# Linear-attention block: statistics and out_W's split moved into the prologue, a second buffer for exp(q), and a gated out_W for the last two batches

## What was changed

The statistics of batches 2 and 3 stand on VectorE ahead of split_x(1), their moments on ScalarE ahead of mask_rec(0), and power_x(3) ahead of the loop. out_W's high and low part are made ahead of the loop. exp(q) has two buffers, by the parity of the batch. For the last two batches, 6 and 7, GpSimd multiplies out_W's columns by the gate (wg_f), ScalarE and GpSimd split the product into a high and a low part, and the last two projections use these parts; the multiplication of their output by the gate is gone, and batch 6 is finished by one addition on VectorE (finish_next), where it had a product there and an addition on GpSimd. residual(b) stands one iteration earlier for b = 0 to 4.

```diff
@@ -49,6 +49,10 @@
         w_f = {n: sb(f"w{n}_f", [P, C, D]) for n in "qkv"}
         w_hi = {n: sb(f"w{n}_hi", [P, C, D], F32R) for n in "qkvo"}
         w_lo = {n: sb(f"w{n}_lo", [P, C, D], F32R) for n in "qkvo"}
+
+        wg_f = {n: sb(f"wg{n}_f", [P, C, D]) for n in (B - 2, B - 1)}
+        w_hi.update({n: sb(f"wg{n}_hi", [P, C, D], F32R) for n in (B - 2, B - 1)})
+        w_lo.update({n: sb(f"wg{n}_lo", [P, C, D], F32R) for n in (B - 2, B - 1)})
         emb_sb = sb("emb_sb", [P, C, 2 * D])
         NV = 2 * B + 14
         vec = sb("vec", [P, NV])
@@ -96,7 +100,7 @@
         ek_tok = sb("ek_tok", [P, T, D])
         qmax = sb("qmax", [P, T, HEADS])
         q_sh = sb("q_sh", [P, T, D])
-        eq = sb("eq", [P, C, N])
+        eq = sb("eq", [P, 2, C, N])
         v_tok = sb("v_tok", [P, T, D])
         ctx_bd = sb("ctx_bd", [P, C, HC, W])
         qrec = sb("qrec", [P, T, HEADS])
@@ -163,8 +167,9 @@
         res_done, stored = sem("res_done"), sem("stored")
         last_done, last_stored = sem("last_done"), sem("last_stored")
         full_done = sem("full_done")
+        wg_f_done, wg_hi_done, wg_lo_done = sem("wg_f_done"), sem("wg_hi_done"), sem("wg_lo_done")
         yhat_l_done = sem("yhat_l_done")
-        ve_l_done, rstd_l_done, gated_done = sem("ve_l_done"), sem("rstd_l_done"), sem("gated_done")
+        ve_l_done, rstd_l_done, next_done = sem("ve_l_done"), sem("rstd_l_done"), sem("next_done")
         silu_done = sem("silu_done")
 
         x_dram = x.rearrange("b (p t) d -> p b t d", t=T)
@@ -192,7 +197,10 @@
                          cond.rearrange("b d -> (b d)").partition_broadcast(P)).then_inc(gate_in, 16)
             sp.dma_start(outb_bc[:, :], out_b.partition_broadcast(P)).then_inc(gate_in, 16)
             for b in range(L):
-                sp.wait_ge(res_done, b + 1)
+                if b < L - 1:
+                    sp.wait_ge(res_done, b + 1)
+                else:
+                    sp.wait_ge(next_done, 1)
                 sp.dma_start(out_dram[:, b, :, :], x_all[:, b, :, :]).then_inc(stored, 16)
             sp.wait_ge(stored, 16 * L)
 
@@ -371,7 +379,7 @@
                     pe.wait_ge(y_done, L)
                 for t in range(T):
                     for h in range(C):
-                        ins = mm(ps_y[:, t, h * HC * W:(h + 1) * HC * W], eq[:, h, t * P:(t + 1) * P],
+                        ins = mm(ps_y[:, t, h * HC * W:(h + 1) * HC * W], eq[:, b % 2, h, t * P:(t + 1) * P],
                                  ctx_bd[:, h, :, :], start=True, stop=True)
                     if t == T - 1 or b == L:
                         ins.then_inc(y_mm, 1)
@@ -394,10 +402,12 @@
                 if b == 0:
                     pe.wait_ge(w_hi_done["o"], 1)
                     pe.wait_ge(w_lo_done["o"], 1)
+                if b == L - 1:
+                    pe.wait_ge(wg_lo_done, 2)
                 for t in tiles:
                     toks = slice(t * P, (t + 1) * P)
                     ins = project_tok(out_bank[b][:, t, :], lambda c: s_hi[:, b, c, toks],
-                                      lambda c: s_lo[:, b, c, toks], "o")
+                                      lambda c: s_lo[:, b, c, toks], b if b == L - 1 else "o")
                 if T - 1 in tiles:
                     ins.then_inc(o_mm, 1)
 
@@ -412,7 +422,7 @@
                 pe.wait_ge(s_lo_done, L + t + 1)
                 toks = slice(t * P, (t + 1) * P)
                 project_tok(out_last[t], lambda c: s_hi[:, L, c, toks],
-                            lambda c: s_lo[:, L, c, toks], "o").then_inc(o_mm, 1)
+                            lambda c: s_lo[:, L, c, toks], L).then_inc(o_mm, 1)
 
             pe.wait_ge(ones_done, 1)
             keep_busy(7)
@@ -628,14 +638,18 @@
                 dve.tensor_tensor(s_lo[:, L, :, toks], yt_last[t][:, :, toks],
                                   s_hi[:, L, :, toks].bitcast(F32), ALU.subtract).then_inc(s_lo_done, 1)
 
+
+            def finish_next():
+                dve.wait_ge(o_mm, L)
+                dve.wait_ge(xres_done, L)
+                dve.tensor_tensor(x_all[:, L - 1, :, :], out_bank[L - 1][:, :, :], x_all[:, L - 1, :, :],
+                                  ALU.add).then_inc(next_done, 1)
+
             def finish_last(t):
                 dve.wait_ge(o_mm, L + t + 1)
-                dve.tensor_tensor(out_last[t], out_last[t], gate_bc[:, L, :], ALU.mult).then_inc(gated_done, 1)
-                dve.wait_ge(gated_done, t + 1)
                 if t == 0:
                     dve.wait_ge(xres_done, B)
-                dve.tensor_tensor(x_all[:, L, t, :], out_last[t], x_all[:, L, t, :],
-                                  ALU.add).then_inc(last_done, 1)
+                dve.tensor_tensor(x_all[:, L, t, :], out_last[t], x_all[:, L, t, :], ALU.add).then_inc(last_done, 1)
 
             stats_x(0)
             dve.wait_ge(vec_in, 16)
@@ -658,11 +672,12 @@
             weight_lo("v")
             k_max(0)
             weight_lo("q")
+            stats_x(2)
+            stats_x(3)
             split_x(1)
             q_max(0)
             q_shift(0)
             k_reciprocal(0)
-            stats_x(2)
             dve.wait_ge(emb_mm, 1)
             dve.scalar_tensor_tensor(out=emb_o[:, :, :],
                                      in0=ps_s[:, 0, 0:2 * C * B].rearrange("p (j b) -> p j b", b=B), scalar=0.5,
@@ -680,7 +695,6 @@
                                       sng_v.unsqueeze(2).to_broadcast([P, C, B]), ALU.mult).then_inc(affine_done, 1)
                     dve.tensor_tensor(shift_h[:, :, :], scale_h[:, :, :],
                                       snb_v.unsqueeze(2).to_broadcast([P, C, B]), ALU.mult).then_inc(emb_h_done, 1)
-                    stats_x(3)
                     dve.wait_ge(emb_h_done, 2)
                     dve.scalar_tensor_tensor(out=h_bias[:, :, :].rearrange("p b c -> p c b"),
                                              in0=emb_o[:, C:2 * C, :], scalar=0.5, in1=shift_h[:, :, :],
@@ -723,7 +737,7 @@
             split_s_last(0)
             gate_o(L - 2)
             split_s_last(1)
-            gate_o(L - 1)
+            finish_next()
             finish_last(0)
             finish_last(1)
 
@@ -788,9 +802,9 @@
 
             def exp_q(b):
                 act.wait_ge(qt_mm, b + 1)
-                if b >= 1:
-                    act.wait_ge(y_mm, b)
-                nc.scalar.activation(eq[:, :, :], ps_x[:, :, :], ACT.Exp).then_inc(eq_done, 1)
+                if b >= 2:
+                    act.wait_ge(y_mm, b - 1)
+                nc.scalar.activation(eq[:, b % 2, :, :], ps_x[:, :, :], ACT.Exp).then_inc(eq_done, 1)
 
             def tanh_h(b):
                 act.wait_ge(yt_mm, b + 1)
@@ -851,16 +865,17 @@
             copy_v(0)
             hi_x(1)
             copy_ek(0)
+            moments_x(2)
+            moments_x(3)
+            act.wait_ge(w_in["o"], 16)
+            nc.scalar.activation(w_hi["o"][:, :, :], w_raw["o"][:, :, :], ACT.Identity).then_inc(w_hi_done["o"], 1)
             mask_rec(0)
-            moments_x(2)
 
             for b in range(1, L):
                 if b >= 3:
                     hi_s(b - 3)
                 exp_q(b - 1)
                 exp_k(b)
-                if b == 1:
-                    moments_x(3)
                 hi_x(b + 1)
                 if b + 3 < B:
                     moments_x(b + 3)
@@ -872,10 +887,10 @@
                 moments_y(b - 1)
                 if b >= 2:
                     half_h(b - 2)
-                else:
-                    act.wait_ge(w_in["o"], 16)
-                    nc.scalar.activation(w_hi["o"][:, :, :], w_raw["o"][:, :, :],
-                                         ACT.Identity).then_inc(w_hi_done["o"], 1)
+                if b in (2, 3):
+                    act.wait_ge(wg_f_done, b - 1)
+                    nc.scalar.activation(w_hi[L - 3 + b][:, :, :], wg_f[L - 3 + b][:, :, :],
+                                         ACT.Identity).then_inc(wg_hi_done, 1)
                 if b == 2:
                     act.wait_ge(affine_done, 2)
                     nc.scalar.activation(h_full[:, :, :], h_scale[:, L - 2:B, :], ACT.Identity,
@@ -966,8 +981,18 @@
                 nc.gpsimd.tensor_tensor(x_all[:, b, :, :], o_g[:, b % 4, :, :], x_all[:, b, :, :],
                                         ALU.add).then_inc(res_done, 1)
 
-
-            res_at = {2: (0,), 3: (1,), 4: (2,), 5: (3, 4), 6: (5, 6)}
+            def gated_weight(b):
+                nc.gpsimd.tensor_tensor(wg_f[b][:, :, :], w_raw["o"][:, :, :],
+                                        gate_bc[:, b, :].unsqueeze(1).to_broadcast([P, C, D]),
+                                        ALU.mult).then_inc(wg_f_done, 1)
+
+            def gated_weight_lo(b):
+                pool.wait_ge(wg_hi_done, b - (L - 2))
+                nc.gpsimd.tensor_tensor(w_lo[b][:, :, :], wg_f[b][:, :, :], w_hi[b][:, :, :].bitcast(F32),
+                                        ALU.subtract).then_inc(wg_lo_done, 1)
+
+
```

(16 more changed lines are left out.)

## The program it belongs to

```python
def reference(x, emb, gate, ...):                 # x (8, 256, 256); emb = gate = cond (8, 1, 256)
    xn = layer_norm(x, norm_g, norm_b)
    q, k, v = (heads(xn @ W + b) for W, b in ((Wq, bq), (Wk, bk), (Wv, bv)))
    q = softmax(q, axis=-1)                       # over the 16 channels of a head
    k = softmax(k, axis=1)                        # over the 256 tokens
    ctx = einsum('bnhd,bnhl->bhdl', k, v)
    y = einsum('bnhd,bhdl->bnhl', q, ctx).reshape(B, T, D)
    scale, shift = split(silu(emb) @ emb_W + emb_b, 2, axis=-1)
    h = layer_norm(y, sn_g, sn_b) * (1.0 + scale) + shift
    return x + gate * (silu(h) @ out_W + out_b)
```

## The kernel as it stood

| what | value |
|---|---|
| time, median of 3 (lowest to highest) | 96.29 us (96.25 to 96.58) |
| the profiled execution: time, span | 96.37 us, 94.6 us |
| PE busy | 86.5 us, 91% |
| PEld busy | 83.4 us, 88% |
| DVE busy | 69.6 us, 74% |
| ACT busy | 55.1 us, 58% |
| POOL busy | 59.4 us, 63% |
| granted TensorE clock | full in every slice |

### Profiler output for the unedited kernel

How to read it: one execution, slowest core, us unless ns; L and a number is a source line. 1 busy time by engine, 2 the same in 40 slices (tenths; PEclk the granted TensorE clock), 3 DMA queues, 4 the chain that set the end, 5 groups by cost and what they waited for, 6 DMA issues and landing times.

```text
span 94.6 us, 2070 instructions
## 1 busy us (share of the span) xinstructions
PE 86.5 (91%) x690; PEld 83.4 (88%) x690; DVE 69.6 (74%) x178; ACT 55.1 (58%) x153; POOL 59.4 (63%) x103
## 2 busy tenths in 40 slices
PE   5999999995999799999999999999999958999930
PEld 5977799994999699999999999999999847999920
DVE  0537891798797289889979978596868644999870
ACT  2405347256856667996797694758466439429300
POOL 6440083028909997399479759999969500688980
PEclk9999999999999999999999999999999999999999
DMA  2999996000000000000000000002000200000566
GB/s 43 297 325 337 387 419 249 0 7 0 0 3 0 7 3 0 0 3 0 0 7 0 0 0 0 7 0 111 0 0 0 111 0 7 7 0 0 222 233 210
DMA packets 4188, 7.09 MB, mean 75 GB/s; under 512 B 465, under 2 KB 1873, under 8 KB 4050
## 3 DMA queue, kind: packets, MB, share of 16 engines
q1 hardware_dynamic: 3744, 6.69, 19.9%
q10 hardware_dynamic: 434, 0.28, 1.0%
HBM read 4.87 MB, written 2.10 MB: 74 GB/s over the span
## 4 chain that ended last, share of the span: by engine, by line
PE 56%; POOL 21%; issue 14%; DVE 2%; POOLq 1%; ACT 1%; ACTq 0%
POOL x_all L966 6%; PE ps_y L374 5%; PE ps_y L361 4%; PE ps_v L291 4%; PE ps_x L230 4%; PE ps_v L295 4%; PE ps_k L217 4%; PE ps_v L293 4%; POOL yhat L948 3%; PE ps_s L387 3%; PE ps_q L295 3%; PE ps_q L291 2%; PE ps_q L293 2%; POOL xhat L921 2%; PE ps_t L331 2%
## 5 line engine op out<-in xcount | busy, mean ns | idle before, releaser
L911 POOL TENSOR_TENSOR rstd<-ve,minus_half 128x2 f32<-128x2 f32 x8 | 5.6, 697 | 12.3 <-ACT nm L766 12.0
L921 POOL TENSOR_SCALAR xhat<-x_all,rstd,nmr 128x256 f32<-128x256 f32 x14 | 8.1, 586 | 5.2 <-PE ps_x L230 4.8
L959 POOL TENSOR_TENSOR x_all<-x_all,gob 128x512 f32<-128x512 f32 x8 | 10.2, 1281 | 0.6
L507 DVE SCALAR_TENSOR_TENSOR xt_lo<-ps_x,xt_hi 128x512 fp32r<-128x512 f32 x8 | 5.5, 692 | 6.3 <-ACT xt_hi L736 6.3
L966 POOL TENSOR_TENSOR x_all<-o_g,x_all 128x512 f32<-128x512 f32 x7 | 8.8, 1289 | 0.5 <-DVE o_g L594 0.5
L374 PE MATMUL ps_y<-ctx_bd,eq 128*128 128x136 f32 x64 | 8.8, 281 | 0.1
L495 DVE BATCH_NORM_STATS2 st<-x_all 128x6 f32<-128x256 f32 x16 | 6.0, 414 | 3.4 <-DMA x_all<-in_x 3.4
L374 PEld LDWEIGHTS ps_y<-ctx_bd,eq 128*128 128x128 f32 x64 | 8.0, 191 | 0.3 <-issue 0.3
L948 POOL TENSOR_SCALAR yhat<-y,rstd,nmr 128x256 f32<-128x256 f32 x14 | 7.7, 556 | 0.7
L281 PE MATMUL ps_k<-xt_hi,wk_hi 128*128 128x256 f32 x28 | 7.9, 305 | 0.0
L749 ACT ACTIVATE ek<-ps_k,nkmax 128x256 f32<-128x256 f32 x16 | 7.4, 477 | 0.7 <-DVE nkmax L524 0.7
(11 more groups left out here) (166 smaller groups left out, 278.9 us busy)
## 6 DMA issues: line engine op xcount, KB each, us to landing
out<-x_all SPq DMA_DIRECT2D x7, 256.0 KB, 2.0
x_all<-in_x SPq DMA_DIRECT2D x1, 1024.0 KB, 8.7
gate_bc<-in_cond SPq DMA_DIRECT2D x1, 1024.0 KB, 9.8
x_all<-in_x SPq DMA_DIRECT2D x2, 256.0 KB, 3.8
emb_sb<-in_emb_W SPq DMA_DIRECT2D x1, 512.0 KB, 5.8
x_all<-in_x SPq DMA_DIRECT2D x1, 512.0 KB, 6.2
wk_raw<-in_Wk SPq DMA_DIRECT2D x1, 256.0 KB, 3.0
wv_raw<-in_Wv SPq DMA_DIRECT2D x1, 256.0 KB, 4.7
```

The costliest lines, as they stand in the source:

```text
L921: ins = nc.gpsimd.tensor_scalar(xhat[:, t, :], x_all[:, b, t, :], rstd1[:, b, t:t + 1], nmr1[:, b, t:t + 1], ALU.mult, ALU.add)
L959: nc.gpsimd.tensor_tensor(x_all[:, b, :, :], x_all[:, b, :, :], gob[:, :].unsqueeze(1).to_broadcast([P, T, D]), ALU.add).then_inc(xres_don ...
```

## Forecast, written ahead of the run

TensorE, busy for 91% of the span, was taken to bound the kernel. Gains of 1.0 + 0.7 + 1.3 + 0.5 = 3.5 us, kept as 3.2 us, took 96.3 to 93.1 us, range 92.4 to 94.3.

## Timing with the edit

Run time went down by 3.8%.

The changed kernel takes 92.50 us (median of 4 runs, 92.37 to 92.92) where the kernel before took 96.27 us: the ratio is 0.962, with a 95% interval of 0.958 to 0.965. The prediction was 93.1 us, with a range of 92.4 to 94.3.

What follows compares the result with a forecast made beforehand.

Steps and rivals of the forecast that it cites:

- first stop: TensorE waiting for xhat of batch 2: two batches' statistics in VectorE's idle time ahead of split_x(1) would remove 1.0 us.
- second stop: TensorE waiting for yhat of batch 0: out_W's low part moved to the prologue would remove 0.7 us.
- third stop: TensorE waiting ahead of the last context product: a second buffer for the exponential of q would remove 1.3 us.
- discount of 0.3 us: Sum cut from 3.5 to 3.2 us: little room on VectorE and ScalarE early, third gap might partly return.
- the gate at the end: Last tile loses its gate multiplication, 0.42 us, batch 6 still needs one VectorE operation: about 0.5 us with the hand-over.
- The other side: GpSimd's added out_W work, net 3.9 us, all ahead of xhat and yhat TensorE awaits: 96.7 us; slower given 0.02.

## Review

### Why the prediction of 93.1 us held for the measured 92.5 us, and where its sum was off

**The main cause.** The kernel went from 96.27 to 92.50 us because TensorE, which sets the pace, no longer stops in three places. Counted from transpose_x(1), the same operation starts 1.22 us earlier behind the first stop, 0.90 us more behind the second and 1.42 us more behind the third: 3.54 us of 3.77 us. With one part undone at a time, the changed kernel lost 0.89 us with out_W's high and low part (and the residuals) back in the loop, 1.46 us with one buffer for exp(q), 1.94 us with the statistics of batches 2 and 3 back in their places, and 0.05 us with the gate of the last two batches back on VectorE. The four add up to 4.34 us, more than 3.77 us, since with the statistics alone put back 0.6 us of the second stop came back too.

**First stop, 1.0 us for xhat (the normalised x) of batch 2: right in mechanism, too small.** The forecast that two batches' statistics fit into VectorE's 2.07 us of idle time held (0.22 us stayed free), and xhat ended at 19.82 us for a transpose at 22.00 us. The stop was worth 1.22 us.

**Second stop, 0.7 us for yhat (the normalised y) of batch 0: right, too small.** The forecast was that GpSimd reached it too late because of out_W's low part, and with the parts back in the loop GpSimd again stood 2.42 us for ScalarE's high part and TensorE 0.92 us for yhat. With out_W's low part out of the way, yhat ended at 28.99 us for a transpose at 29.85 us, residual(0) ahead of it notwithstanding. The stop was worth 0.90 us. The forecast added the first two stops as if separate; they aren't quite. With the statistics alone put back, the kernel lost 1.94 us, 1.2 us by the first stop and 0.6 us by the second, since GpSimd, one xhat late, had no room left for the low part and the residual ahead of y's power.

**Third stop, 1.3 us ahead of the last context product: right, too small.** The forecast was that ScalarE's last exponential of q stood for attend to free the single buffer, and the copy of ek behind it. With two buffers its wait fell from 1.59 to 0.16 us. The stop was worth 1.42 us by the traces and 1.46 us with the single buffer put back. The discount of 0.3 us for waits that might return was not needed: 42 us of loop between the second and the third stop moved as one piece, within 0.01 us.

**Why all three were too small.** The sum took the waits of PE, the products: 1.0, 0.7 and 1.3 us. In the stream a transpose's weight load ran 0.11 us ahead of the transpose; behind a stop both started together and the transpose took 0.66 us instead of 0.60 us. The waits of the weight loads ahead of the three stops, 1.2, 0.9 and 1.5 us, have this in them and come within 0.1 us of what each stop returned. The Trainium skill ("TensorE: Matmul & The Clock Gate", section "Step-by-step: what each phase is for") says that the engine pulls weight loads ahead of products in flight; the traces agree, by the 0.11 us of lead in the stream and its absence behind a stop.

**The step that failed: 0.5 us for the gate at the end.** The forecast was that the last tile's lost multiplication shortens the kernel by what it takes off VectorE. VectorE's path did get 0.55 us shorter; with the gate put back on VectorE the time moved by 0.05 us. Two things stood against it. First, VectorE did not end last in the kernel before: GpSimd's addition for batch 6 ended 0.09 us behind it (91.84 against 91.75 us), and the store of that batch landed after the last tile's. The change took this addition off GpSimd, so this path got shorter too. Second, what then held the end were transfers. The stores of batches 5 and 6 and the two tiles of batch 7, 768 KB, were issued within 1.1 us, the DMA engines were full over the last microseconds (share 0.92 and 1.01, 326 and 368 GB/s), and the last tile's store took 2.9 us to land, where it took 2.0 us with the gate put back. The store of batch 6 could start no earlier, though its data was ready at 86.72 us: it stood in the issuing engine's order behind that of batch 5, which waited for GpSimd until 87.31 us. With the two stores exchanged the kernel took 91.90 us, 0.60 us less; without the store of batch 5, whose output is then missing, 91.49 us, 1.0 us less. The Trainium skill ("DMA: Bandwidth & Descriptors", section "Specifications") gives a limit of about 358 GB/s to HBM for one core; the fullest microseconds of these traces moved 365 to 374 GB/s, slightly more, and the measurement stands.

**The other side, GpSimd's four more operations on out_W ahead of what TensorE waits for, which would have given 96.7 us: did not come about.** GpSimd's busy time rose by 3.7 us, about the 3.9 us reckoned, and TensorE has no wait for GpSimd behind the start. They stand behind normalise_y, where GpSimd has time until the next transpose.

That the undiscounted sum of 3.5 us came near the measured 3.77 us is luck, the sum of two errors: the stops were 0.54 us larger than reckoned, and the end returned next to nothing of its 0.5 us. The 0.3 us taken off the sum went the wrong way, and 92.50 us lies 0.1 us above the lower end of the range.

What stays open: how much of the 0.13 us by which the medians' gain (3.77 us) exceeds the traces' (3.64 us) is the start, where transpose_x(1) began anywhere from 15.03 to 15.54 us in the profiled executions. Also open is what the gate in the columns is worth by itself with the two stores exchanged.

### What to carry to other kernels

Price a stop of TensorE by the idle time of its weight loads, not of its products: here 1.2, 0.9 and 1.5 us against 1.0, 0.7 and 1.3 us, and the former came back. Follow every last path to the landing of its bytes: 0.55 us saved on VectorE were worth 0.05 us, as GpSimd's last addition had ended as late as VectorE and then a ready store stood behind an unready one; exchanging the two stores gave 0.60 us. When a loop runs on one full engine, look at its prologue and its tail for operations that wait in another engine's order, as a GpSimd operation of 1.29 us and a single buffer did here.

### What the runs showed of the hardware

The stores at the end kept the DMA engines full although the whole span averages 76 GB/s: 365 to 374 GB/s in single microseconds, at a share of 1.01 to 1.03. A store of 128 KB that took 2.0 us from issue to landing with the gate on VectorE took 2.9 us when two stores of 256 KB had been issued in the 0.6 us ahead of it. Removing a store of 256 KB there took 1.0 us off the time; exchanging it with the one behind it, with the same bytes, took off 0.6 us.
